# Row maxima from 128-row matmuls instead of 64-row and 1-row ones

**Profile.** How to read it: one execution, slowest core, us unless ns; L and a number is a source line. 1 busy time by engine, 2 the same in 40 slices (tenths; PEclk the granted TensorE clock), 3 DMA queues, 4 the chain that set the end, 5 groups by cost and what they waited for, 6 DMA issues and landing times. The chain is left out here.

```text
span 1967.4 us, 28481 instructions
## 1 busy us (share of the span) xinstructions
PE 1635.0 (83%) x7384; PEld 1027.3 (52%) x7384; DVE 1275.5 (65%) x3386; ACT 994.5 (51%) x2084; POOL 698.8 (36%) x690
## 2 busy tenths in 40 slices
PE   2275689993275769999999999999999999999977
PEld 2144456663143425566566566566565565565653
DVE  6683768546783675766666666676576666666647
ACT  0243224451243333666656656656656656656663
POOL 1023225571023241434334334434433433434443
PEclk9967789995577766999999999999999999999988
DMA  3312100002212000000000000001001001000000
GB/s 87 40 51 75 55 1 1 1 1 64 42 51 75 13 24 20 11 23 20 11 21 19 14 17 19 14 17 24 9 17 25 13 12 25 13 12 22 0 13 22
DMA packets 45056, 48.88 MB, mean 25 GB/s; under 512 B 7008, under 2 KB 31360, under 8 KB 44800
## 3 DMA queue, kind: packets, MB, share of 16 engines
q1 hardware_dynamic: 42880, 43.41, 9.2%
q0 software_dynamic: 2048, 4.20, 0.8%
HBM read 25.16 MB, written 5.51 MB: 16 GB/s over the span
## 5 line engine op out<-in xcount | busy, mean ns | idle before, releaser
L321 POOL TENSOR_TENSOR a_pl<-a_probs,a_ph 128x512 fp32r<-128x512 f32 (+3 forms) x384 | 455.7, 1190 | 725.5 <-ACT a_probs L444 576.5
L438 ACT ACTIVATE a_ph<-a_s 128x512 fp32r<-128x512 f32 (+3 forms) x640 | 342.0, 534 | 400.4 <-PE a_s L522 241.4
L596 DVE TENSOR_REDUCE a_part_max<-a_s 128x1 f32<-128x512 f32 (+2 forms) x628 | 363.6, 605 | 157.1 <-PE a_s L498 104.3
L444 ACT ACTIVATE a_probs<-a_s 128x512 f32<-128x512 f32 (+3 forms) x640 | 340.1, 531 | 0.0
L537 PE MATMUL a_o<-a_ph,a_vh 128*65 128x512 f32 (+3 forms) x640 | 273.7, 428 | 17.4 <-ACT a_ph L438 16.4
L498 PE MATMUL a_s<-a_k_h,a_q_hh 64*128 64x512 f32 (+2 forms) x628 | 258.3, 448 | 6.3 <-DVE a_part_max L596 4.4
L321 DVE TENSOR_TENSOR a_pl<-a_probs,a_ph 128x512 fp32r<-128x512 f32 (+3 forms) x256 | 202.4, 795 | 65.7 <-ACT a_probs L444 63.6
L544 PE MATMUL a_o<-a_pl,a_vh 128*65 128x512 f32 (+3 forms) x640 | 231.8, 362 | 5.6 <-DVE a_pl L321 5.5
L521 PE MATMUL a_s<-a_q_hh,a_k_lh 128*128 128x512 f32 (+3 forms) x640 | 234.2, 366 | 2.3 <-DMA a_q_lm<-a_max_row 2.3
L522 PE MATMUL a_s<-a_q_lm,a_k_h 128*128 128x512 f32 (+3 forms) x640 | 235.5, 368 | 0.0
L539 PE MATMUL a_o<-a_ph,a_vl 128*64 128x512 f32 (+3 forms) x640 | 230.7, 361 | 0.0
(11 more groups left out here) (429 smaller groups left out, 2663.6 us busy)
## 6 DMA issues: line engine op xcount, KB each, us to landing
a_k_h<-a_k_lh SPq DMA_DIRECT2D x64, 128.0 KB, 2.2
a_q_hh<-a_q_hh SPq DMA_DIRECT2D x64, 128.0 KB, 2.3
f0a_w<-w SPq DMA_DIRECT2D x16, 256.0 KB, 3.1
f0b_w<-w SPq DMA_DIRECT2D x16, 256.0 KB, 3.0
a_table<-rot_table SPq DMA_DIRECT2D x1, 2048.0 KB, 8.3
f0a_keys<-f0a_keys_dram SPq DMA_DIRECT2D x16, 112.0 KB, 6.7
f0b_keys<-f0b_keys_dram SPq DMA_DIRECT2D x16, 112.0 KB, 5.9
f0a_nrm_dram<-f0a_nrm SPq DMA_DIRECT2D x1, 1024.0 KB, 4.5
```

Of the source, the lines that this page charges most:

```text
L321: engine.tensor_tensor(pl[n % AHEAD][:, 0:width], probs[n % AHEAD][:, 0:width], ph[n % AHEAD][:, 0:width].bitcast(F32), ALU.subtract)\
L438: act.activation(ph[n % AHEAD][:, 0:width], s2[n % 2][:, 0:width], ACT.Exp, scale=SCALE).then_inc(ph_ready, 1)
L444: act.activation(probs[n % AHEAD][:, 0:width], s2[n % 2][:, 0:width], ACT.Exp, scale=SCALE).then_inc(exp_done, 1)
L596: dve.reduce_max(part_max[:, t, c:c + 1], bank[:, 0:width], AX.X).then_inc(max_done, 1)
```

**Starting point.**

| what | before |
|---|---|
| median of 3 runs (lowest, highest) | 1972.11 us (1969.64, 1973.39) |
| span of the profiled execution | 1967.4 us |
| TensorE matmuls busy | 1635.0 us (83%) |
| VectorE busy | 1275.5 us (65%) |
| ScalarE busy | 994.5 us (51%) |
| GpSimd busy | 698.8 us (36%) |
| maximum matmuls of the sixteen heads (L498) | 628 in the trace, 258.3 us busy, 448 ns each, TensorE idle before them 6.3 us |
| copy of q or k to the other half of the partitions, issue to landing | 2.3 us, 2.2 us |

**Reference program.**

```python
def L0_attn(x, Wq, Wk, Wv, Wo):          # 2 heads, width 128
    k = apply_rope(x @ Wk.T); v = x @ Wv.T
    q = apply_rope(einsum('btd,hkd->bhtk', x, Wq))
    scores = einsum('bhtk,bsk->bhts', q, k) * 128 ** -0.5
    w = softmax(where(causal, scores, -inf))
    out = einsum('bhts,bsk->bhtk', w, v)
    ...
def L1_attn(x, w_q, w_k, w_v, w_o):      # 16 heads, width 64
    q, k, v = (einsum('bsd,hqd->bhsq', x, w) for w in (w_q, w_k, w_v))
    scores = einsum('bhsq,bhtq->bhst', q, k)
    weights = softmax(where(causal, scores, -inf) / 8)
    out = einsum('bhst,bhtv->bhsv', weights, v)
    ...
```

**Change tried.** In the sixteen-head stage the maximum pass multiplies all 128 rows of q_hh (q's high part twice) by all 128 rows of k_lh (k's low part and k's high part) instead of 64 rows by the high part in k_h1. It waits for the copy of q and for the write of k's low part where it waited for the copy of k; qk now waits for the copy of k. In the first attention the row of maxima and the row of -1 are the first rows of 128-row tiles whose other rows are set to zero, and the matmul that subtracts the maxima takes all 128 rows. GpSimd sets these tiles at the start of that stage.

```diff
--- before.py
+++ after.py
@@ -490,13 +490,14 @@
                     width = min(BANK, (t + 1) * P - c * BANK)
                     diag = c == t // PER
                     if t % PER == 0 and c == 0:
-                        pe.wait_ge(kh_copied[t // PER], 16 * h + 16)
+                        pe.wait_ge(qh_copied[t // PER], 16 * h + 16)
+                        pe.wait_ge(proj_free, USES * h + t // PER + 1)
                     banks = max_banks(h)
                     if n >= len(banks):
                         pe.wait_ge(max_done, NC * h + n + 1 - len(banks))
                     dst = banks[n % len(banks)]
-                    mm = pe.matmul(dst[:, 0:width], q_hh[par][0:DH, t * P:(t + 1) * P],
-                                   k_h1[par][0:DH, c * BANK:c * BANK + width], start=True, stop=not diag)
+                    mm = pe.matmul(dst[:, 0:width], q_hh[par][:, t * P:(t + 1) * P],
+                                   k_lh[par][:, c * BANK:c * BANK + width], start=True, stop=not diag)
                     if diag:
                         mm = pe.matmul(dst[:, width - P:width], sh.identb[:], sh.mask_qk[:],
                                        start=False, stop=True)
@@ -512,7 +513,7 @@
                     width = BANK - P * r
                     diag = k >= PER * qb
                     if k == 0:
-                        pe.wait_ge(qh_copied[qb], 16 * h + 16)
+                        pe.wait_ge(kh_copied[qb], 16 * h + 16)
                     if n == 0:
                         pe.wait_ge(mrow_loaded[par], loads(h, par))
                     if n >= 2 or not (known(h) and h == 0):
@@ -640,6 +641,7 @@
     RB = BANK // RW
     SCALE = float(D) ** -0.5
     AHEAD = 4
+    CONSTS = 4 + heads
     LAG = 2
     PREP = [("rotate", 0, 1.5), ("rotate", 1, 1.5)]
     for b in range(BLOCKS):
@@ -668,8 +670,8 @@
         part_max = sb("part_max", [P, T, T // PER])
         row_max = sb("row_max", [P, T])
         turned_max = [sb(f"turned_max{i}", [T, P], F32R) for i in range(heads)]
-        max_row = [sb(f"max_row{i}", [1, N], F32R) for i in range(heads)]
-        minus_one = sb("minus_one", [1, P], F32R)
+        max_row = [sb(f"max_row{i}", [P, N], F32R) for i in range(heads)]
+        minus_one = sb("minus_one", [P, P], F32R)
         one = sb("one", [P, 1])
         probs = [sb(f"probs{i}", [P, BANK]) for i in range(AHEAD)]
         ph = [sb(f"ph{i}", [P, BANK], F32R) for i in range(AHEAD)]
@@ -746,16 +748,21 @@
             sp.dma_start(table[:], table_dram).then_inc(table_loaded, 16)
             sp.dma_start(wv[:], wv_dram).then_inc(wv_loaded, 16)
             sp.dma_start(wo[:], wo_dram).then_inc(wo_loaded, 16)
+            sp.wait_ge(consts, CONSTS)
             for h in range(heads):
                 sp.wait_ge(turned_out, h + 1)
-                sp.dma_start(max_row[h][:].bitcast(F32), turned_max[h][:].bitcast(F32))\
+                sp.dma_start(max_row[h][0:1, :].bitcast(F32), turned_max[h][:].bitcast(F32))\
                   .then_inc(mrow_loaded[h], 16)
 
         @block.gpsimd
         def _(pool):
-            pool.memset(minus_one[:].bitcast(F32), -1.0).then_inc(consts, 1)
+            pool.memset(minus_one[:].bitcast(F32), 0.0).then_inc(consts, 1)
             pool.memset(one[:], 1.0).then_inc(consts, 1)
             pool.memset(part_max[:], LOWEST).then_inc(consts, 1)
+            for h in range(heads):
+                pool.memset(max_row[h][:].bitcast(F32), 0.0).then_inc(consts, 1)
+            pool.wait_ge(consts, CONSTS - 1)
+            pool.memset(minus_one[0:1, :].bitcast(F32), -1.0).then_inc(consts, 1)
 
             def emit(what, n, h):
                 if what == "rotate":
@@ -832,7 +839,7 @@
                 mm.then_inc(v_psum, 1)
             pe.wait_ge(vl_ready, BLOCKS)
             pe.wait_ge(w_loaded, 16)
-            pe.wait_ge(consts, 3)
+            pe.wait_ge(consts, CONSTS)
 
             def emit(what, n, h):
                 if what == "rotate":
@@ -922,7 +929,7 @@
         def _(dve):
             norm_vector(dve, norm, sh.x)
             standardize(dve, norm, u, sh.x, u_ready)
-            dve.wait_ge(consts, 3)
+            dve.wait_ge(consts, CONSTS)
             for g in range(BLOCKS):
                 dve.wait_ge(vh_ready, g + 1)
                 ts = slice(PER * g, PER * g + PER)
```

**Estimate beforehand.** The prediction took TensorE to bound the kernel where the change acts. Its terms summed as 1972 - 140 - 18 + 2 = 1816 us, set at 1822 us for unseen stalls, range 1785 to 1880 us.

**After the run.** The edit saved 7.7% of the run time.

The changed kernel takes 1820.21 us (median of 4 runs, 1819.39 to 1820.98), the kernel before 1970.88 us beside it (1967.64 to 1973.39). The ratio is 0.9234, 95% interval 0.9221 to 0.9247: 150.7 us less.

The account below looks back on a forecast made before the run.

Parts of the forecast that it names:

- The direction and the limit: Sixteen-head stage: TensorE, busy 98.69 of 100 us, sets the pace, so nearly every nanosecond taken from it moves the end.
- 640 matmuls, nearly all alone between matmuls of 128 rows: Sixteen-head stage: 40 chunks in each of 16 heads, nearly every maximum matmul alone; 640 x 0.29 = 186 us of TensorE.
- 0.29 us each: Around each maximum matmul: steps of 0.32 and 0.43 us become 2 x 0.23 us, 0.29 us less.
- About three quarters of 186 us, because VectorE will hold TensorE up more often: Sixteen-head stage: 140 us counted, as VectorE's reductions, with two banks to fill, would hold TensorE up more often.
- 18 us of 23 in the first attention: First attention: 80 one-row matmuls with the same two gaps give 80 x 0.29 = 23 us, of which 18 counted.
- The new waits: Maxima also wait for k's low half and the copy of q: 2 us for the first head, little else.
- The memsets: First attention: they run on GpSimd while TensorE still waits for the normalized input, so given nothing.
- The strongest way to slower: Gaps belong to the order and stay; 16 heads each wait 2.3 us more, 37 us: 2009 us; chance of slower 0.04.

**Why the prediction was right, and where its terms were off.**

**The main cause: the number of rows changed twice around each maximum matmul, and no longer does.** Between matmuls of 128 rows, one of 64 rows (or of one row, in the first attention) doesn't get its weights loaded under the matmul ahead of it, and the next 128-row one doesn't get its own loaded under it: in the trace before, both loads start only with their own matmuls. Before, 0.75 us went from the 128-row matmul ahead to the one behind; after, 0.45 us. Put back to 64 rows, with the same tiles and waits, the kernel took 1945.96 us instead of 1820.21 us: 125.8 of the 150.7 us hang on the number of rows in the sixteen heads. With the first attention alone put back it took 1849.20 us, 29.0 us more, of which the trace places 26.5 us in that attention. And a 64-row matmul isn't slow in itself: with each issued twice, 640 more of them cost 128.1 us, or 0.20 us each, which is the 0.195 us of their average 435 columns. Nor is it the wait for VectorE to free the bank: with the reductions cut to 128 columns in the kernel before, the 0.75 us stayed.

The Trainium skill, page "TensorEngine Tiling (Array Packing)", section "Key Properties", says that changing the tiling mode drains TensorE; matmuls of 64 rows and of 128 rows are different modes there. The traces agree that a change costs time: about 0.3 us for each stay in the other mode, some 0.1 us of it at each end and 0.1 us at the first matmul inside, whose own weights load in the open. They show starts and no drain, so how the loss divides between a drain and the uncovered loads stays open.

**The direction and the limit** were read rightly. TensorE was busy 98.69 of 100 us at the full clock, so the forecast was that what it no longer does moves the end. After the change it is still busy 95 to 98 of 100 us, and the granted clock of those windows is 0.97 to 1.00 of full speed (2.4 GHz). The 98.69 was one of the busiest windows; over 800 to 1300 us the mean was 97.0 of 100 before and 96.5 after.

**The total, 1822 us against 1820.21 us, was closer than its terms, and that is luck.** The forecast took 140 us from the sixteen heads, 18 us from the first attention, and gave back 2 us for waits and 6 us for unseen stalls. The traces give 125.5 us and 24.8 us. Four terms were off, and their errors cancelled:

- "640 matmuls, nearly all alone between matmuls of 128 rows" was the step that failed most. The 600 maximum matmuls of fifteen heads stand in 462 groups in the trace before; the others stand directly behind another maximum matmul, and such a pair shares one stay. The other 40 belong to the first head, whose maximum pass runs ahead of any second pass. Its part of the stage became 8.0 us shorter (54.1 us before, 46.1 us after), but by another way, said below.
- "0.29 us each" holds behind a 512-column matmul. Behind the 128-column mask matmul it is less: before, 0.60 us from the mask ahead to the mask behind a 512-column chunk, after, 0.36 us, so 0.24 us.

Timeline of TensorE before, around such a chunk:

```profile
1315.22 0.23 PE L524 MATMUL a_s<-mask_kq,identb 128*128 128x128 bf16 x1
1315.39 0.50 PE L498 MATMUL a_s<-a_k_h,a_q_hh 64*128 64x512 f32 x1
1315.82 0.23 PE L501 MATMUL a_s<-mask_qk,identb 128*128 128x128 bf16 x1
```

Timeline of both engine parts (PE, PEld) after:

```profile
1223.17 0.23 PE L525 MATMUL a_s<-mask_kq,identb 128*128 128x128 bf16 x1
1223.17 0.20 PEld L499 LDWEIGHTS a_s<-a_k_lh,a_q_hh 128*128 128x128 f32 x1
1223.21 0.48 PE L499 MATMUL a_s<-a_k_lh,a_q_hh 128*128 128x512 f32 x1
...
1223.53 0.23 PE L502 MATMUL a_s<-mask_qk,identb 128*128 128x128 bf16 x1
```

The weight load of L499 takes 0.20 us, and the mask ahead of it streams only 128 columns, so most of the load shows: the matmul behind L499 starts 0.32 us after it, and not 0.23 us. Set side by side in the two timelines, stays with the same neighbours and widths saved 0.28 us on average where no mask is ahead (327 stays) and 0.19 us behind a mask (135 stays). That is 327 x 0.28 + 135 x 0.19 = 117 us, and the fifteen heads gave back 117.5 us.

- "About three quarters of 186 us, because VectorE will hold TensorE up more often" gave a product near the measured one for the wrong reason. The quarter was never there to be had: fewer stays and smaller ones make up all of it. With VectorE's reductions cut to 128 columns the changed kernel gained 8.3 us, where that reason asked for 40 us or more; 7.2 us of them lie in the first head's part, and the part of the fifteen heads took 1027.1 us, where it took 1026.5 us. The figure behind the reason doesn't come out either: 68.34 x 1,070 / 930 is 78.6 and not 76, and the stage was 1198 us long and not 1,070 us. In the view of waits (total us, times, longest us) TensorE's wait for the reductions hardly grew, by 0.7 us; that for VectorE to free the bank of the output projection grew more, from 6.5 to 13.8 us. Before:

```profile
PE a_s L498 <- DVE a_part_max L596: 4.4, 8, 0.6
```

After:

```profile
PE a_s L499 <- DVE a_part_max L597: 5.1, 12, 1.2
...
PE a_s L499 <- DMA a_q_hh<-a_q_hh: 4.3, 2, 3.4
```

- "18 us of 23 in the first attention" was too careful: the traces give 24.8 us, and the one with that part put back 26.5 us. All 80 one-row matmuls stood alone between full ones, so there the count held, and none of the 23 us was lost to another engine.

**What the prediction didn't have: the clock in the first head.** In the first head's maximum pass the 64-row matmuls stand among each other and short masks. There the granted clock was 0.50 (1.2 GHz) with 64 rows, though TensorE was busy nearly without a gap, and it rose to 1.00 (2.4 GHz) with 128 rows. Table by window (length, busy us and count of PE, PEld, DVE, ACT and POOL, PE's clock, DMA share, GB/s), first with 64 rows put back and all else changed, then the changed kernel:

```profile
702.10:738.00 35.90, 34.24 (x90) 19.70 (x89) 26.49 (x48) 6.28 (x13) 0.00 (x0) 0.50 0.06 15
...
710.00:722.00 12.00, 9.64 (x50) 6.22 (x48) 11.89 (x22) 1.98 (x6) 0.00 (x0) 1.00 0.10 22
```

The first head's part took 56.3 us in the one and 46.1 us in the other. In the changed kernel VectorE, busy 11.89 of 12 us, sets the pace there, which fits with the 7.2 us that the reductions of 128 columns gained in this part. How many of the 8.0 us come from the clock and how many from the rows themselves, no run tells apart.

**The new waits** were put at 2 us for the first head. The trace has TensorE waiting 4.3 us for the copy of q, where it waited 1.9 us for the copy of k, 2.4 us more. With 64 rows and the new waits the first head's part was 2.2 us longer than before (56.3 against 54.1 us) and the part of the later heads no longer (1141.1 against 1144.0 us), so the 2 us were right and the new waits are not on the path of the later heads. The memsets cost nothing, as forecast: the last of them starts at 203.7 us, and the normalized input is first written at 204.9 us.

The strongest way to slower, in which the gaps belong to the place in the order and stay, is refuted by the timelines: the order is the same, and the gaps are gone; with 64 rows put back in the same order they are there again.

**What to carry to other kernels.**

Look for matmuls of 64 rows or fewer that stand one by one between matmuls of 128 rows. In this kernel, where TensorE set the pace, each such stay cost about 0.3 us, more than the 0.23 us that 512 columns take. Fill the rows up, with zeros or with something useful that lies there already, as the twice-stored high part and the low part do, or put the narrow matmuls together so that many share one stay. Count stays, not matmuls, and look at what stands ahead of each: behind a mask of 128 columns part of a 128-row weight load of 0.20 us still showed, and a stay there gave back 0.19 us on average and not 0.28 us. And split the time of a stage by its parts before giving a gain to a cause: the gain of cutting the reductions to 128 columns lay almost wholly in one head of sixteen.

**What the runs showed of the hardware.**

- A 64-row and a 128-row matmul of 512 columns cost the same at the full clock, 0.23 us from start to start, once neighbours have the same number of rows. In the part of the fifteen heads 600 more of them cost 114.6 us with 64 rows and 107.0 us with 128 rows, so the doubled rows cost nothing.
- In the first head's maximum pass the granted clock fell to 0.50 within a few us of its start and stayed there in all four traces with 64 rows (the kernel before, 64 rows put back, each 64-row matmul twice, and reductions cut to 128 columns in the kernel before) and rose to 1.00 in all four with 128 rows. TensorE was busy 34.24 of 35.90 us where it was 0.50 with 64 rows put back, and 9.64 of 12 us where it was 1.00 in the changed kernel. The clock of the whole run hardly shows it, 0.910 before and 0.906 after.
- A stay of 64-row matmuls among 128-row ones loses time in three places, about 0.1 us each: going in, at the first matmul inside, whose weights load in the open, and going out (0.32, 0.34, 0.23, 0.23, 0.33 us from start to start in a group of four 64-row matmuls between two of 128 rows). I had expected the loss at the two ends alone.
- Matmuls of 65 rows (the output projection) show no gap going in: behind a 128-row matmul of 512 columns the first 65-row one starts 0.23 us later (in the run with 64 rows put back, 1302.74 and 1302.97 us). A 64-row stay behind four of them cost as much as one behind 128 rows: in 22 places with a 128-column chunk, from the first of the four to the mask behind the chunk, 0.85 us before and 0.57 us after. No run isolates going out to 128 rows. Timeline with 64 rows put back:

```profile
1302.74 0.39 PE L523 MATMUL a_s<-a_q_lm,a_k_h 128*128 128x512 f32 x1
...
1302.97 0.61 PE L555 MATMUL a_ob<-a_wo,a_block_out 65*128 65x129 f32 x4
```

The same page of the Trainium skill, "TensorEngine Tiling (Array Packing)", section "Available Configurations", lists tiles of 128, 64 and 32 rows. 65 rows are too many for a tile of 64, so by that list they count with 128, and the trace agrees: no gap going in.

- The number of columns of the weights made no such gap. A value matmul with 64 columns of weights stands between two with 65, and starts 0.23 us behind the first; the next starts 0.24 us behind it (1074.67, 1074.90 and 1075.14 us in the timeline of the changed kernel, lines L538, L540 and L545).
